# V kept in two copies of 17 columns per head, the next batch's eight V projections made in the third group of a pass

## What was changed

V gets two copies, one for batches of even number and one for odd. From the second pass on all eight V projections of a batch are made one pass earlier, one in each of the periods 21 to 28 (jobs `VN`), and none in the first group. The first pass keeps its six projections. The weights are 17 columns wide instead of 32, so the product writes 17 of every 32 partitions of `ov`, which VectorE zeroes once at the start; GpSimd sets only the ones in `vaug`.

```diff
@@ place_jobs
-        for t, p in zip(range(EARLY_V, RT), [0, 1, 3, 4, 6, 8], strict=True):
-            jobs[p].append(("V", t))
+        if not carry:
+            for t, p in zip(range(EARLY_V, RT), [0, 1, 3, 4, 6, 8], strict=True):
+                jobs[p].append(("V", t))
...
         if nxt:
-            jobs[p0 + 7].append(("V", 0))
-            jobs[p0 + 8].append(("V", 1))
+            for t in range(RT):
+                jobs[2 * NPER + 1 + t].append(("VN", t))
...
-            vaug = sba("vaug", [P, RT, H, 32])
+            vaug = sba("vaug", [P, 2, RT, H, HD + 1])
@@ gpsimd
-            nc.gpsimd.memset(vaug[:, :, :, :].rearrange("p t h c -> p (t h c)"), 0.0).then_inc(pool_self, 1)
-            pool.wait_ge(pool_self, n(pool_self))
-            nc.gpsimd.memset(vaug[:, :, :, HD:HD + 1], 1.0).then_inc(vaug_made, 1)
+            for i in range(2):
+                last = nc.gpsimd.memset(vaug[:, i, :, :, HD:HD + 1], 1.0)
+            last.then_inc(vaug_made, 1)
@@ scalar
-                nc.scalar.copy(vaug[:, t, :, 0:HD],
+                nc.scalar.copy(vaug[:, half, t, :, 0:HD],
...
                     if kind == "V":
-                        v_part(job[1])
+                        v_part("V", job[1], b % 2)
+                    elif kind == "VN":
+                        v_part("VN", job[1], (b + 1) % 2)
@@ vector
+            nc.vector.memset(ov[:, :], 0.0).then_inc(ov_made, 1)
@@ tensor
+            pe.wait_ge(ov_made, 1)
...
-                    if kind == "V":
-                        project("V", job[1])
+                    if kind in ("V", "VN"):
+                        project(kind, job[1])
...
-                    if g == 0 and is_diag(l) and kt >= EARLY_V:
+                    if not carry and g == 0 and is_diag(l) and kt >= EARLY_V:
                         evacuated("V", kt)
...
-                        last = nc.tensor.matmul(ov[32 * h:32 * (h + 1), QC - w:QC],
-                                                vaug[:, kt, g * GH + h, :], probs[:, u % NPROBS, h % 2 * HP + h // 2, 0:w],
+                        last = nc.tensor.matmul(ov[32 * h:32 * h + HD + 1, QC - w:QC],
+                                                vaug[:, b % 2, kt, g * GH + h, :], probs[:, u % NPROBS, h % 2 * HP + h // 2, 0:w],
...
                 if nxt:
-                    evacuated("V", EARLY_V - 1)
+                    evacuated("VN", RT - 1)
```

More of the change, by code:

```diff
@@ L343, in layer_kernel @@
         bias_cut_ready, bias_placed, made = sem("bias_cut_ready"), sem("bias_placed"), sem("made")
-        vaug_made = sem("vaug_made")
+        vaug_made, ov_made = sem("vaug_made"), sem("ov_made")
         idx_in, idx_read, idx_padded = sem("idx_in"), sem("idx_read"), sem("idx_padded")
@@ L645, in x_part, with v_part @@
                                m[:, 0:D].rearrange("p (k r) -> p k r", k=KD)).then_inc(high_ready, 1)
-            def v_part(t):
+            def v_part(kind, t, half):
                 act.wait_ge(misc_act, n(misc_act))
-                k, m = banks.of("V", t)
-                nc.scalar.copy(vaug[:, t, :, 0:HD],
+                k, m = banks.of(kind, t)
+                nc.scalar.copy(vaug[:, half, t, :, 0:HD],
                                m[:, 0:D].rearrange("p (h c) -> p h c", h=H)).then_inc(bank_free[k], 1)
@@ L707, in _ @@
             for t in range(EARLY_V):
-                v_part(t)
+                v_part("V", t, 0)
             act.wait_ge(scale_ready, 1)
```

## What the kernel has to compute

```python
x = x + attn(layernorm(x))
x = x + ffn(layernorm(x))
# attn: qkv = x @ w_qkv + b_qkv; q, k = rmsnorm(q) * q_ln_w, rmsnorm(k) * k_ln_w
#       probs = softmax(causal(q k^T / sqrt(16))); return (probs v) @ w_out + b_out
# ffn:  gate = x @ lut[gate_idx]^T; up = x @ lut[up_idx]^T
#       return (silu(gate) * up) @ lut[down_idx]^T
```

## The kernel as it stood

| | |
|---|---|
| median of three runs | 862.86 us (861.91 to 865.53) |
| the profiled execution's own time | 865.67 us |
| its span in the trace | 863.9 us |
| TensorE matmul busy | 736.8 us (85%) |
| VectorE busy | 732.0 us (85%) |
| ScalarE busy | 526.1 us (61%) |
| GpSimd busy | 244.0 us (28%) |
| mean granted TensorE clock | 0.968 |

### Profiler output for the unedited kernel

How to read it: one execution, slowest core, us unless ns; L and a number is a source line. 1 busy time by engine, 2 the same in 40 slices (tenths; PEclk the granted TensorE clock), 3 DMA queues, 4 the chain that set the end, 5 groups by cost and what they waited for, 6 DMA issues and landing times.

```text
span 863.9 us, 19894 instructions
## 1 busy us (share of the span) xinstructions
PE 736.8 (85%) x7366; PEld 421.6 (49%) x7366; DVE 732.0 (85%) x2198; ACT 526.1 (61%) x1054; POOL 244.0 (28%) x246
## 2 busy tenths in 40 slices
PE   3755888888989888898988889988798999999998
PEld 2522444434655443465544345543354666556665
DVE  7778989999988999998899999889943778777775
ACT  2621687887668788866888877788894122121211
POOL 5510354545435454533545443000000000000000
PEclk9955899999999999999999999999999999999999
DMA  6253001023230102323010232300011101111100
GB/s 208 57 140 98 2 3 50 27 62 87 76 99 2 50 27 63 88 71 103 3 50 26 63 87 66 108 3 3 3 50 50 49 18 44 37 50 49 50 25 24
DMA packets 52667, 46.94 MB, mean 54 GB/s; under 512 B 6774, under 2 KB 46297, under 8 KB 52572
## 3 DMA queue, kind: packets, MB, share of 16 engines
q1 hardware_dynamic: 50572, 43.37, 17.8%
q10 hardware_dynamic: 2000, 2.31, 0.9%
HBM read 28.61 MB, written 16.78 MB: 53 GB/s over the span
## 4 chain that ended last, share of the span: by engine, by line
DVE 43%; PE 34%; ACT 12%; DMA 4%; issue 3%; SPq 1%; ACTq 1%; DVEq 0%; POOL 0%; POOLq 0%
DVE maxj L877 12%; DVE mfull L881 10%; ACT probs L762 8%; PE sc L1338 7%; PE ov L1424 5%; PE mx L1203 4%; PE mx L1483 4%; DVE picked L1121 4%; PE sc L1255 3%; PE mx L1228 3%; DMA xin<-in_L_attn_x_dram 2%; PE mx L1338 2%; DVE xnT L1026 2%; DVE hhi L1026 2%; PE sc L1250 1%
## 5 line engine op out<-in xcount | busy, mean ns | idle before, releaser
L762 ACT ACTIVATE probs<-sc,escale 128x512 f32<-128x512 f32 (+1 forms) x640 | 378.9, 649 | 69.1 <-PE sc L1255 58.7
L626 POOL TENSOR_TENSOR wlook<-wlook,picked 128x484 f32<-128x484 f32 x144 | 177.9, 1242 | 246.4 <-DVE picked L1121 245.9
L877 DVE CUSTOM_DVE_ANT_0 maxj<-mx,causal 128x128 bf16<-128x128 f32 (+3 forms) x512 | 219.2, 485 | 9.9 <-PE mx L1228 8.1
L881 DVE TENSOR_REDUCE mfull<-mx 128x1 f32<-128x512 f32 x256 | 162.3, 682 | 19.8 <-PE mx L1228 19.4
L1424 PE MATMUL ov<-probs,vaug 128*32 128x256 f32 (+1 forms) x2560 | 163.1, 369 | 0.0
L1228 PE MATMUL mx<-ks,qs 48*128 48x512 f16 (+3 forms) x768 | 117.2, 342 | 47.4 <-DVE mdiag L877 18.7
L1255 PE MATMUL sc<-qs,ks 50*128 50x256 f16 (+1 forms) x1280 | 118.7, 264 | 29.2 <-ACT probs L762 28.5
L1424 PEld LDWEIGHTS ov<-probs,vaug 128*32 128x32 f32 x2560 | 65.8, 110 | 67.6 <-issue 41.1
L571 POOL TENSOR_TENSOR rstd<-var,minus_half 128x4 f32<-128x4 f32 (+1 forms) x12 | 15.4, 1284 | 292.3 <-DVE var L817 292.3
L716 ACT ACTIVATE probs<-sc,gate_scale 128x512 f32<-128x512 f32 x40 | 27.5, 687 | 111.9 <-PE sc L1338 81.3
L1255 PEld LDWEIGHTS sc<-qs,ks 50*128 50x128 f16 x1280 | 47.4, 95 | 86.8 <-ACT probs L762 69.4
(11 more groups left out here) (156 smaller groups left out, 1221.5 us busy)
## 6 DMA issues: line engine op xcount, KB each, us to landing
parts_scratch<-parts SPq DMA_DIRECT2D x16, 512.0 KB, 3.2
qs<-parts_scratch SPq DMA_DIRECT2D x90, 64.0 KB, 2.3
ks<-parts_scratch SPq DMA_DIRECT2D x90, 64.0 KB, 2.2
xres<-in_L_attn_x_dram SPq DMA_DIRECT2D x32, 128.0 KB, 2.2
x_scratch<-x2t SPq DMA_DIRECT2D x32, 128.0 KB, 1.7
xin<-x_scratch SPq DMA_DIRECT2D x8, 512.0 KB, 4.1
out_dram<-x2t SPq DMA_DIRECT2D x32, 128.0 KB, 1.8
xin<-in_L_attn_x_dram SPq DMA_DIRECT2D x3, 1024.0 KB, 7.0
```

What stands on the lines that cost most here:

```text
L626: nc.gpsimd.tensor_tensor(w, w, picked[:, step % 2, 0:LW], ALU.add).then_inc(picked_free, 1)
L762: nc.scalar.activation(probs[:, u % NPROBS, par * HP:(par + 1) * HP, 0:w], sc_bank(u, par)[:, :, 0:w], ACT.Exp, scale=escale[:, 0:1]).then ...
L877: last = nc.vector.tensor_tensor_reduce(out=maxj[:, k, col:col + w], in0=src, in1=causal[:, BANK - w:], scale=1.0, scalar=LEAST, op0=ALU.a ...
L881: last = nc.vector.reduce_max(mfull[:, at], src, AX_X)
```

## Measured

About level: a run takes 0.35% less time than it did.

The changed kernel took 862.16 us in the median of 20 runs, the kernel before 865.03 us in as many: 0.9965 of it (95% interval 0.9954 to 0.9977), a gain of 0.35%. The 862.86 us of before were a low draw of three runs.

What follows compares the result with a forecast made beforehand. VectorE was taken to bound the third group of the middle passes, TensorE to carry the chain around pass boundaries; 862.9 - 8.5 removed + 4.8 added = 859.2 us, range 853.0 to 866.0.

Steps and rivals of the forecast that it cites:

- The mechanism: Pass boundaries, third group: V projections leave TensorE's chain at the boundary, 8.5 us removed; the fuller third group adds 4.8 us.
- the forecast's 8.5 us: Boundaries and first pass: V projections leave the chain, 2 x 2.45 + 2.86 + 0.7 = 8.5 us removed.
- 4.8 us for eight projections in each of three third groups: Third groups of three passes: 0.2 us of new waiting per moved projection, 24 x 0.2 = 4.8 us added.
- The forecast of a full TensorE: Third group: 4.1 more projections per 15 us bring TensorE from 12.10 to 15.0 us, no slack left.
- Its 3.65 us for a period: Third group: a period takes about 3.65 us, so 15 us take 4.1 more projections, 2.9 us on TensorE.
- the way to the other side: Third group loses 8.6 us, low clock at the boundary 1.5 us in each of three passes: 867.5 us; slower by over 0.5%: 0.20.
- Worth nothing: Narrower weights, PSUM bank zeroing and shorter GpSimd fill: no gain, as weight loads overlap matmuls and fills are off the chain.

## Review

### Why the prediction held, and which of its terms were off

The forecast was 859.2 us from 862.86, a gain of 3.7 us. Measured were 2.9 us (865.03 to 862.16 us in 20 runs each, ratio 0.9965, 0.9954 to 0.9977), within the range of 853 to 866; a second comparison, 4 runs against 25, gave 4.7 us (0.9945, 0.9928 to 0.9963). The mechanism held. Some terms did not, and errors of opposite sign offset each other, so that the sum came so close is in part luck. The highest chance, 0.42, stood on a gain of over 0.5%; the measured 0.35% is in the next class, as the forecast of 0.43% itself was.

Lengths below are from traces, between the starts of the copies with which VectorE ends each group's maxima, one for each group. A boundary is the stretch from the last such copy of one pass to the first of the next; half clock is 1.2 GHz.

**The main cause.** At the boundary between two passes TensorE carries the chain of waits, and the V projections lay on it. Moving them into the third group, where VectorE had set the pace and TensorE had slack, took their TensorE time off that chain. With the last pass alone as before, its boundary took 34.30 us, as before the change (34.39), against 31.27 and 32.52 in two traces of the changed kernel. With TensorE's time put back in the changed kernel (seven products of V's size in each of six periods of every pass but the first, no bank shared, no copy on ScalarE) the kernel took 1.0018 of the time before (1.0005 to 1.0032), and the last boundary 35.27 us. The products put back are somewhat longer than the projections, 1.02 against 0.82 to 0.94 us, so this shows that TensorE's time is enough to explain the gain, not its exact share. The 17-column weights alone took 0.9990 (0.9979 to 1.0001).

**What the change removes at the boundaries: 6.3 us forecast, 7.4 and 6.4 measured.** Of the forecast's 8.5 us, 2 x (1.03 + 0.71) + 2.86 = 6.3 were projections of the first groups. In two traces of the changed kernel the three boundaries and the stretches behind them shrank by 6.27 + 1.09 = 7.4 us and by 6.4 us. The forecast left out the bias product ahead of each projection, 0.11 to 0.33 us on the chain before: with it the same pieces come to 8.1 us (an estimate from the chain). It also left out the half clock, which took 10.2 us of the second boundary in the first trace and 3.4 of the last in the second, where the kernel before had 3.4 and none. These two omissions pull against each other.

**What it adds in the third and fourth groups: 2.7 us forecast, 2.3 measured.** The forecast had 4.8 us for eight projections in each of three third groups, less 2.1 us for one projection taken off the chain in each fourth group. The forecast of a full TensorE came out: 14.84 of 15 us, before 12.10. Its 3.65 us for a period was too long there, as the ten periods of a third group took 33.6 us. The third groups grew by 0.50 to 0.65 us. The stretch to the next copy, which was to lose 0.7 us, grew by 0.20 to 0.23 instead. So the net is nearly right, but neither part shows as forecast. Net, a moved projection cost 0.1 us; with the third pass's V put back where it was, the two stretches shrank again by 0.72 us. The chain in the third group, VectorE's alone before, now holds six projections in 24 us of the third pass. How much of the cost is that and how much the shared bank was not measured apart.

**The clock: named only as the way to the other side, with no share in the sum.** This is the term that was missing. Worked out from the mean granted clock (span times twice what it lacks of 1), TensorE spent 55 us of a run at half clock before (0.968 in the median of 25 runs) and 62 us after (0.964 of 20); over the 25 runs of the kernel before, each us at half clock goes with 0.24 us more time. So some 7 x 0.24 = 1.7 us were given back, an estimate, and part of it stands in the boundaries' measured lengths already. The forecast's bad case put the whole of it at the boundaries; the largest loss stood elsewhere, in the fourth group of the last pass, where the first trace of the changed kernel lost 3.0 us with 10.4 us at half clock and the second, the same program, 0.7 us with 3.4. The trace with TensorE's time put back had no half clock at any boundary (0.972 over its runs), which fits a clock that follows how full TensorE is. That it does so was not shown apart from the time itself: with four extra products in each of eleven periods of the last pass the half clock after them was gone, but they stood where TensorE had no wait and cost 3.0 us of their own.

The Trainium skill (TensorE: Matmul & The Clock Gate, section "HAM oscillation — how this bites in real kernels") reckons half of the throttled time as lost. Here it was 0.24 us over runs and 0.32 between two traces of one program, less than half. That fits the chain in such a stretch, part of which is ScalarE's: its piece at 616.66 us took 0.70 us at half clock, and one at 543.10 us took 0.72 at full clock.

**"Worth nothing".** The narrower weights and the shorter GpSimd fill were priced at zero. They came to 1.0 us by the medians (866.11 to 865.14), with an interval that reaches zero. The one trace does not say where: it is 1.6 us shorter than the trace before, 0.5 before the first copy and 0.8 at the first boundary, but the start with the same weights took 76.17 us in another trace, 0.1 less than before, and the boundary differs by as much between traces of one program. The Trainium skill (TensorE: Matmul & The Clock Gate, section "LDWEIGHTS (loading the stationary operand)") has a load's time go with its columns; the trace agrees in the difference, 12 ns for 15 columns, not in proportion, as 17 columns still take 97 ns against 109 for 32.

### What to carry to other kernels

Move a job off the stretch where its own engine carries the chain of waits and into one where another engine does, even if that fills the receiving engine: here a projection of 0.8 to 0.9 us with its bias product cost 0.1 us net in the third and fourth groups, and six of them taken off the last pass's first group shortened it by 2.2 to 3.4 us. Count every instruction of the job, the small ones ahead of it too. Count what the emptied stretch then does to TensorE's clock: here its mean fell from 0.968 to 0.964, and the largest loss stood far from the change. Put filler where the trace shows a wait, not merely where the program has a wait instruction. Where two traces of one program differ by 2 us, compare stretches between common marks, with the half-clock time in each beside it, before reading any cause from the ends.

### What the runs showed of the hardware

- Stretches at half clock came at different places in two traces of the same program: 10.2 us at the second boundary and 13.7 us late in the last pass in one; 3.4 us at each of these two places and 3.4 at the last boundary in the other. Both had 3.4 us at the first boundary.
- Four bf16 products of 128x256 took 0.54 us from their first start to the next instruction's. Put ahead of scores that had not waited, they left waits of 0.4 to 0.8 us ahead of the next scores, and a group of ten periods took 3.0 us more.
- The products with V take 379 ns in the median whether they write 17 or 32 partitions of each quarter; only the load of their weights is shorter, 97 ns against 109.
